# Expert tokens in units of 64, two units of different experts side by side in TensorE's columns

**Profile.** One profiled execution on the slowest core, in us unless ns is written; L12 is line 12 of the kernel. 1 busy time (PEld: TensorE's weight loads), 2 busy tenths in 40 slices (PEclk: granted clock), 3 DMA queues, 4 the chain that ended last, 5 costly groups with the idle time before them and its releaser, 6 DMA issues.

```text
span 361.5 us, 7512 instructions
## 1 busy us (share of the span) xinstructions
PE 342.5 (95%) x1861; PEld 202.1 (56%) x1862; DVE 219.8 (61%) x852; ACT 167.8 (46%) x490; POOL 57.5 (16%) x76
## 2 busy tenths in 40 slices
PE   8699999999999999999999858999999999999983
PEld 3457576657666666777777324544544544544531
DVE  4999999999999824565567881243343343343340
ACT  3968879887988795443442300231121131121120
POOL 1300000000000039000000067522111122111121
PEclk9999999999999999999999996999999999999998
DMA  7914970000000005801001599950100000000000
GB/s 231 358 60 167 386 262 0 0 0 0 0 0 0 0 2 197 329 31 58 29 29 61 150 392 303 404 121 11 56 20 29 3 29 20 30 27 29 3 0 3
DMA packets 16417, 34.60 MB, mean 96 GB/s; under 512 B 1878, under 2 KB 2682, under 8 KB 16270
## 3 DMA queue, kind: packets, MB, share of 16 engines
q1 hardware_dynamic: 13278, 26.50, 20.5%
q0 software_dynamic: 2976, 7.68, 6.6%
q10 hardware_dynamic: 144, 0.20, 0.3%
HBM read 29.17 MB, written 7.09 MB: 100 GB/s over the span
## 4 chain that ended last, share of the span: by engine, by line
PE 50%; issue 30%; POOL 11%; DVE 2%; POOLq 1%; ACT 0%; DVEq 0%
PE bankA L1201 12%; PE bankA L1138 11%; PE bankC L1182 10%; PE bankB L1163 9%; POOL mid L445 5%; POOL result L454 4%; POOL taker L411 2%; PE bankR L1121 2%; PE bankA L1262 2%; PE bankT L1227 1%; PE bankT L1149 1%; PE bankR L1235 1%; PE bankA L1101 1%; PE bankB L1243 0%; POOLq L141 0%
## 5 line engine op out<-in xcount | busy, mean ns | idle before, releaser
L731 DVE TENSOR_SCALAR ring<-tabs,lists 128x280 bf16<-128x280 f16 x330 | 79.5, 285 | 1.2
L486 ACT ACTIVATE ring<-tabs,lane_half 128x128 bf16<-128x128 f16 x208 | 65.8, 395 | 0.0
L1365 PE MATMUL bankB<-w_sb,xT 128*128 x136 | 64.4, 619 | 0.9 <-ACT xT L626 0.8
L1374 PE MATMUL bankA<-w_sb,part 128*128 x136 | 61.3, 593 | 1.3 <-ACT part L633 1.3
L1201 PE MATMUL bankA<-beta,lhs 128*128 128x512 f32 x200 | 51.7, 402 | 0.0
L1138 PE MATMUL bankA<-ring 128*128 128x280 bf16 (+27 forms) x603 | 45.9, 228 | 0.0
L633 ACT ACTIVATE part<-bankC,b_col 128x128 f32<-128x128 f32 x68 | 19.4, 368 | 55.9 <-PE bankC L1381 55.9
L1138 PEld LDWEIGHTS bankA<-ring 128*128 128x128 bf16 x603 | 40.3, 97 | 2.9 <-issue 0.6
L1365 PEld LDWEIGHTS bankB<-w_sb,xT 128*128 128x128 f32 x136 | 25.6, 198 | 27.4 <-issue 27.4
L1201 PEld LDWEIGHTS bankA<-beta,lhs 128*128 128x128 f32 x200 | 35.8, 188 | 6.6
L1374 PEld LDWEIGHTS bankA<-w_sb,part 128*128 128x128 f32 x136 | 24.6, 190 | 26.4 <-issue 26.4
(11 more groups left out here) (162 smaller groups left out, 366.5 us busy)
## 6 DMA issues: line engine op xcount, KB each, us to landing
w_sb<-in_L_ffn_W SPq DMA_DIRECT2D x16, 1024.0 KB, 11.9
node_rows<-xrow SPq DMA_DIRECT2D x10, 257.0 KB, 3.1
xrow<-in_x SPq DMA_DIRECT2D x9, 256.0 KB, 7.1
xrow<-in_L_ffn_b SPq DMA_DIRECT2D x1, 2048.0 KB, 13.5
w_graph<-in_L_gnn_wn SPq DMA_DIRECT2D x4, 256.0 KB, 4.8
w_graph<-in_L_gnn_wc SPq DMA_DIRECT2D x1, 1024.0 KB, 6.7
tabs<-tables POOLq DMA_DIRECT2D x1, 328.5 KB, 6.8
mid<-node_rows,node_i POOLq DMA_INDIRECT x17, 8.5
```

Of the source, the lines that this page charges most:

```text
L486: last = nc.scalar.activation(ring[:, r, 0:P], iota16[:, 0:P], ACT.Sign, scale=-1.0, bias=lane_half[:, bass.ds(i * TPC + r, 1)])
L731: last = V.tensor_scalar(ring[:, r, P:OH], iota16[:, :], key[:, bass.ds(i * TPC + r, 1)], 1.0 if r in on_act else 2.0, ALU.is_equal, ALU.mult)
L1365: last = mm(bankB[:, :], xT[:, c * P:(c + 1) * P], w1_sb[:, bass.ds(e * (KC * H) + c * H, H)], start=c == 0, stop=c == KC - 1)
L1374: last = mm(bankA[0][:, :], hidT[:, c * P:(c + 1) * P], w2_sb[:, bass.ds(e * (KC * H) + c * H, H)], start=c == 0, stop=c == KC - 1)
```

**Timings so far.**

| what | value |
|---|---|
| median time | 363.64 us |
| the profiled execution: its time, its span | 363.26 us, 361.5 us |
| TensorE busy over the span, granted clock | 95%, 0.986 of full |
| TensorE busy 245 to 345 us, granted clock | 100%, 1.00 |
| VectorE, ScalarE, GpSimd busy in 285 to 305 us | 7.59, 4.41, 2.94 of 20 us |
| first index row ready (node_i), first gather issued | 209.08, 209.98 us |
| VectorE from node_i to the first xs_norm | 208.89 to 216.25 us |
| first up: start, length, granted clock of 215 to 225 us | 218.57 us, 6.76 us, 0.66 |
| second up: start, length | 226.88 us, 3.70 us |
| xs_norm, copy of h, b2 added, result on VectorE, each | 0.55, 0.69, 0.75, 0.74 us |
| last down: start, length; last store's issue | 351.94, 3.69; 356.97 us |

**Task.**

```
x = x + gnn(layernorm(x))          # alpha + mean of the neighbours' beta + bias
xt = layernorm(x)
probs = softmax(xt @ Wr + br)
G, idx = max(probs), argmax(probs)
h1 = relu(xt @ W1[idx] + b1[idx])  # 512 -> 512
y  = G * (h1 @ W2[idx] + b2[idx])  # 512 -> 512
x  = x + y
```

**Patch.** A unit is 64 slots of one expert; 1,250 tokens need at most 27 units, taken as 28. A round j works on the units 2j and 2j+1, which may belong to different experts: the even one in lanes 0 to 63, the odd one in lanes 64 to 127. There are R = 14 rounds. Each product becomes, for each of the four chunks, two matmuls with 64 stationary columns: the even unit's tokens against its expert's weights where they lie, the odd unit's tokens against a copy of its expert's weights (w1s, made by ScalarE, and w2s, made by VectorE, 128x2048 float32 each round). The relu becomes eight pieces of 64 columns, each with the bias of its unit. The b2 rows come by one gather of GpSimd a round instead of one broadcast of the whole b2 to all partitions. Tables by tile (17 entries) become tables by unit (28). VectorE's, ScalarE's and GpSimd's loops over the rounds are unrolled; TensorE's loop stays.

The diff, cut to its core:

```diff
 ROW = H + 2
-TOKT = (N - NEXP) // P + NEXP
-SLOTS = TOKT * P
+U = P // 2
+UNITS = (N - NEXP) // U + NEXP
+R = -(-UNITS // 2)
+UN = 2 * R
+SLOTS = R * P
 PAD_SRC, PAD_DST = 16384, 8192
...
     t[:, T_IOTA:T_BASE] = np.arange(WC, dtype=np.float16).view(np.float32)
-    t[:, T_SMALL:T_PAD] = np.arange(TOKT)
+    t[:, T_SMALL:T_UNIT] = np.arange(UN)
+    t[:, T_UNIT:T_PAD] = np.arange(UN).reshape(R, 2).T.reshape(-1)
     t[:, T_BASE:T_BASE + ETP] = [SB * (P * i + b) for i in range(NT) for b in BASE]
...
         xT = sb("xT", [P, KC * P], f32)
-        y_out = xrow[:, 0:H]
-        b2_b = xrow[:, NT * ROW - NEXP * H:]
+        w1s = xrow[:, 0:KC * H]
+        w2s = xrow[:, KC * H:2 * KC * H]
+        b2_g = xrow[:, 2 * KC * H:2 * KC * H + 2 * H].rearrange("p (b n) -> p b n", b=2)
         hid = sb("hid", [P, H], f32)[:, :]
...
         chunk = sb("chunk", [P, SB, P], f16)
-        lane_hot = chunk[:, :, :]
+        lane_hot = chunk[:, :, 0:U]
         tabs = sb("tabs", [P, T_COLS], f32)
...
         iota8 = tabs[:, T_SMALL:T_SMALL + NEXP]
-        iota_tiles = tabs[:, T_SMALL:T_PAD]
+        iota_units = tabs[:, T_SMALL:T_UNIT]
+        unit_order = tabs[:, T_UNIT:T_PAD]
         iota16 = tabs[:, T_IOTA:T_BASE].bitcast(f16)
...
-            sp.wait_ge(s("rows_stored"), 16 * NT)
-            sp.dma_start(b2_b, b2.rearrange("e n -> (e n)").partition_broadcast(P)).then_inc(s("b2_loaded"), 16)
-            sp.wait_ge(s("y_stored"), 16 * TOKT)
+            sp.wait_ge(s("y_stored"), 16 * R)
...
             pool.wait_ge(s("nodes_ready"), 1)
-            for j in range(TOKT):
+            def gather_rows(j):
                 pool.indirect_dma_start(rows[:, j, :], None, node_rows,
...
+            def gather_b2(j):
+                wait_for(pool, s("b2_added"), j - 1)
+                pool.indirect_dma_start(b2_g[:, j % 2, :], None, b2,
+                                        bass.IndirectOffsetOnAxis(ap=exp_row[:, j:j + 1], axis=0),
+                                        bounds_check=last_exp, oob_is_err=False).then_inc(b2_got[j % 2], 16)
             def store_result(j):
-                wait_for(pool, s("took"), j)
                 pool.wait_ge(s("y_ready"), j + 1)
-                take_wait(s("took"), 1)
-                pool.indirect_dma_start(out, bass.IndirectOffsetOnAxis(ap=row_at[:, :], axis=0), y_out, None,
+                pool.indirect_dma_start(out, bass.IndirectOffsetOnAxis(ap=out_i[:, j:j + 1], axis=0), y_out, None,
                                         bounds_check=last_node, oob_is_err=False).then_inc(s("y_stored"), 16)
-            store_result(0)
-            with pool.Fori(1, TOKT) as j:
+            for j in range(AHEAD):
+                gather_rows(j)
+            pool.wait_ge(s("exp_rows"), 2)
+            for j in range(2):
+                gather_b2(j)
+            for j in range(AHEAD, R):
+                gather_rows(j)
+            for j in range(R):
                 store_result(j)
+                if j + 2 < R:
+                    gather_b2(j + 2)
...
                 act.wait_ge(s("h_turned"), j + 1)
-                act.wait_ge(s("b1col_ready"), j + 1)
                 for c in range(KC):
-                    last = nc.scalar.activation(hidT[:, c * P:(c + 1) * P], bankC[:, c * P:(c + 1) * P], ACT.Relu,
-                                                bias=b1_col[:, c:c + 1])
+                    for h in range(2):
+                        at = c * P + h * U
+                        last = nc.scalar.activation(hidT[:, at:at + U], bankC[:, at:at + U], ACT.Relu,
+                                                    bias=b1_sel[:, 2 * j + h, c:c + 1])
                 last.then_inc(s("hT_ready"), 1)
+            def w1_copy(j):
+                e = act.value_load(exp_i[0:1, 2 * j + 1:2 * j + 2], min_val=0, max_val=NEXP - 1)
+                wait_for(act, s("h_done"), j)
+                nc.scalar.copy(w1s, w1_sb[:, bass.ds(e * (KC * H), KC * H)]).then_inc(s("w1s_ready"), 1)
+            act.wait_ge(s("rows_stored"), 16 * NT)
+            act.wait_ge(s("w1_loaded"), 16 * NEXP)
+            act.wait_ge(s("experts_ready"), 1)
+            w1_copy(0)
             xs_evac(0)
-            with act.Fori(0, TOKT - 1) as j:
+            act.wait_ge(s("b1_ready"), 2)
+            for j in range(R - 1):
                 xs_evac(j + 1)
+                w1_copy(j + 1)
                 relu(j)
-            relu(TOKT - 1)
+            relu(R - 1)
...
             dve.wait_ge(s("ranked"), NT)
-            tiled = ch.mark(V.tensor_scalar(tiles_i[:, :], bankC[:, P:P + NEXP], P / 2 - 0.5, 1.0 / P, ALU.add, ALU.mult))
+            tiled = ch.mark(V.tensor_scalar(tiles_i[:, :], bankC[:, P:P + NEXP], U / 2 - 0.5, 1.0 / U, ALU.add, ALU.mult))
             ranked = rank_of(NT - 1, NT)
...
             ch.link(V.tensor_tensor(slot_tile[:, :], slot_tile[:, :], rank_tile[:, :], ALU.add))
-            sh = [P, NT, TOKT]
-            ch.link(V.tensor_tensor(tile_hot[:, :, :], iota_tiles.unsqueeze(1).broadcast_to(sh),
+            sh = [P, NT, UN]
+            ch.link(V.tensor_tensor(tile_hot[:, :, :], unit_order.unsqueeze(1).broadcast_to(sh),
                                     slot_tile[:, :].unsqueeze(2).broadcast_to(sh), ALU.is_equal))
...
             dve.wait_ge(s("at_slots"), 1)
-            V.tensor_scalar(node_i[:, :], bankC[:, 2 * P:2 * P + TOKT], 1.0, 0.0, ALU.subtract,
+            V.tensor_scalar(node_i[:, :], bankC[:, 2 * P:2 * P + R], 1.0, 0.0, ALU.subtract,
                             ALU.max).then_inc(s("nodes_ready"), 1)
-            V.tensor_scalar(empty[:, :], bankC[:, 2 * P:2 * P + TOKT], 0.0, float(SLOTS), ALU.is_equal, ALU.mult)
+            V.tensor_scalar(empty[:, :], bankC[:, 2 * P:2 * P + R], 0.0, float(SLOTS), ALU.is_equal, ALU.mult)
             dve.wait_ge(s("nodes_ready"), 1)
...
-            ft = [P, TOKT, NEXP]
+            ft = [P, UN, NEXP]
             ch.link(V.tensor_tensor(tiles_to[:, :], first_slot[:, :], tiles_i[:, :], ALU.add))
-            ch.link(V.tensor_tensor(past[:, :, :], iota_tiles.unsqueeze(2).broadcast_to(ft),
+            ch.link(V.tensor_tensor(past[:, :, :], iota_units.unsqueeze(2).broadcast_to(ft),
                                     tiles_to[:, :].unsqueeze(1).broadcast_to(ft), ALU.is_ge))
...
             V.tensor_copy(exp_i[:, :], exp_f[:, :]).then_inc(s("experts_ready"), 1)
+            for h in range(2):
+                V.tensor_copy(exp_row[h * U:(h + 1) * U, :],
+                              exp_f[h * U:(h + 1) * U, :].rearrange("p (j t) -> p t j", t=2)[:, h, :]
+                              ).then_inc(s("exp_rows"), 1)
             ch.link(V.tensor_tensor(exp_hot[:, :, :], iota8.unsqueeze(1).broadcast_to(ft),
...
             b1v = b1T[:, :].rearrange("p (e c) -> p c e", c=KC)
-            assert TOKT * NEXP <= H
+            assert UN * NEXP <= H
             for c in range(KC):
-                prod = (bias_b, part)[c % 2][:, 0:TOKT * NEXP].rearrange("p (j e) -> p j e", e=NEXP)
+                prod = (bias_b, part)[c % 2][:, 0:UN * NEXP].rearrange("p (j e) -> p j e", e=NEXP)
                 ch.link(V.tensor_tensor(prod, exp_hot[:, :, :], b1v[:, c:c + 1, :].broadcast_to(ft), ALU.mult))
                 last = V.tensor_reduce(b1_sel[:, :, c:c + 1].squeeze(2), prod, AX, ALU.add)
-            ch.link(last)
+            last.then_inc(s("b1_ready"), 1)
+            dve.wait_ge(s("b1_ready"), 2)
...
                 wait_for(dve, s("xs_turned"), j)
-                r = rows[:, bass.ds(j, 1), :].squeeze(1)
+                r = rows[:, j, :]
                 V.tensor_scalar(xn[:, :], r[:, 0:H], r[:, H:H + 1], r[:, H + 1:H + 2], ALU.subtract,
...
                 V.tensor_copy(hid, bankB[:, :]).then_inc(s("h_out"), 1)
-                wait_for(dve, s("hT_ready"), j)
-                V.tensor_copy(b1_col[:, :], b1_sel[:, bass.ds(j, 1), :].squeeze(1)).then_inc(s("b1col_ready"), 1)
...
-                e = dve.value_load(exp_i[0:1, bass.ds(j, 1)], min_val=0, max_val=NEXP - 1)
-                r = rows[:, bass.ds(j, 1), 0:H].squeeze(1)
-                V.scalar_tensor_tensor(r, b2_b[:, bass.ds(e * H, H)], gate_s[:, bass.ds(j, 1)], r, ALU.mult,
+                dve.wait_ge(b2_got[j % 2], 16 * (j // 2 + 1))
+                r = rows[:, j, 0:H]
+                V.scalar_tensor_tensor(r, b2_g[:, j % 2, :], gate_s[:, j:j + 1], r, ALU.mult,
                                        ALU.add).then_inc(s("b2_added"), 1)
...
                 wait_for(dve, s("y_stored"), j * 16)
-                r = rows[:, bass.ds(j, 1), :].squeeze(1)
-                V.tensor_copy(row_at[:, :], out_i[:, bass.ds(j, 1)])
-                V.scalar_tensor_tensor(y_out, bankA[0][:, :], gate_s[:, bass.ds(j, 1)], r[:, 0:H], ALU.mult,
+                V.scalar_tensor_tensor(y_out, bankA[0][:, :], gate_s[:, j:j + 1], rows[:, j, 0:H], ALU.mult,
                                        ALU.add).then_inc(s("y_ready"), 1)
+            def w2_copy(j):
```

(122 more changed lines are left out.)

**After the run.** Faster: a run takes 3.3% less time than it did.

The changed kernel takes 351.69 us (median of 4 runs, 350.16 to 352.01), against 363.38 us for the kernel before (4 runs): a ratio of 0.9671, 95% interval 0.9636 to 0.9706, or 3.3% less. The profiled executions have spans of 350.1 and 361.5 us. Beside the last of the runs further down, one execution of the kernel before took 371.91 us at a granted clock of 0.944, where all other executions here had 0.976 or more; it was in a slower state of the chip and is left out.

What follows compares the result with a forecast made beforehand. The prediction took TensorE to pace the expert stage. It summed 363.6 - 23.2 + 2.8 + 1.7 + 2.4 + 1.1 - 0.4 = 348.0 us and said 349, range 344 to 360 us.

Steps and rivals of the forecast that it cites:

- Three rounds fall away: Expert stage on TensorE: three fewer rounds of a 128-token tile, 7.75 us each, save 23.2 us.
- The halves stream at the same time: TensorE's products: 64-column matmuls overlap, so doubling them costs nothing; read from the router's eight 32-column matmuls in 0.36 us.
- Imperfect overlap: TensorE's rounds: an allowance of 0.2 us a round, 14 rounds, adds 2.8 us.
- The copies are hidden in a steady round: Weight copies, 1.6 us on ScalarE and about 2 us on VectorE, fit in those engines' slack.
- The second up waits 1.7 us for its copy: Start of the expert stage: the second product waits for its weight copy, adding about 1.7 us.
- VectorE's larger tables: Ahead of the first product: tables growing from 17 to 28 entries add about 2.4 us.
- The longer relu: End of the kernel: the relu is longer by about 1.1 us.
- the helper ahead of the store: End of the kernel: this helper goes, giving 0.4 us back.

Runs made afterwards that it cites:

- the last of the runs further down: Changed kernel with each product's four even-unit matmuls first, then its four odd-unit ones: 401.78 us, ratio 1.1059 to the kernel before.

**Why the prediction was nearly right, and where it was not.**

The main cause of the outcome: the number of rounds falls from 17 to 14, and a round, though it has twice the matmuls, lasts 8.34 us instead of 7.75, because the matmuls of the two units run at the same time on the two halves of the columns. Between the second and the last up this is 12 rounds in 100.10 us instead of 15 in 116.27, 16.17 us less; 4.8 us of the span are given back ahead of and behind that stretch, 1.4 of which lie in the graph part and are scatter, and the median fell from 363.38 to 351.69 us. That the overlap carries it is shown by the run in which each product's even matmuls come first and its odd ones after: with half of the overlap gone the round took 11.88 us and the kernel 401.78 us.

The prediction was 349 us, range 344 to 360. One term of the sum was far off, and some others in part. That the total came within 2.7 us is in part luck: the term for the overlap alone was 5.5 us short, and a first up 1.3 us shorter than before, which was not in the sum, and tables that cost 0.5 us less than forecast gave some of it back. Its steps:

- Three rounds fall away, at 7.75 us each 23.2 us. Right: products of full width in the changed kernel (14 rounds, the odd unit's expert left out) have a round of 7.74 us, and took 345.47 us beside 364.76 for the kernel before, 19.3 us less; what the change costs at the two ends is still in that time.
- The halves stream at the same time, read from the router's eight 32-column matmuls in 0.36 us. Right: the odd one starts 0.01 us after the even one, and pairs follow at 0.43 us. Two tiles of 64 columns over 512 elements thus overlap like the router's short ones.
- Imperfect overlap costs 0.2 us a round, 2.8 us in all. This is the term that was mis-sized: it is 0.59 us a round, 14 x 0.59 = 8.3 us, and not for the reason given, since inside a product the overlap is complete. It is paid where the array goes from halves to the full width or back, 0.30 us for each product with its two changes. One tiny full-width matmul put into the middle of each product made the round 0.53 us longer and the kernel 359.85 us; the same matmul on 64 columns made it 0.10 us longer, and 354.7 us; there the changed kernel would take 352.8 us, scaled by the kernel before. The router's rows had held part of this: its four chunks, each two matmuls, lie side by side, and two matmuls over 128 elements are about 2 x 0.11 = 0.22 us at the pace of the turns (four in 0.44 us). So by this estimate some 0.14 of its 0.36 us were not streaming, near the 0.10 + 0.05 us that the changed kernel pays from the first pair to the full-width matmul behind the last. The rows were read as proof of the overlap and not for their remainder.
- The copies are hidden in a steady round. Right: with the weights copied in the first round only, and one column in each later one, the round stayed at 8.34 us. Their lengths were off both ways, 1.90 us on ScalarE against 1.6 (a straight line through the two lengths that it was drawn from gives 1.45), 1.23 us on VectorE against 2.
- The second up waits 1.7 us for its copy. Right: it waited 1.76 us.
- VectorE's larger tables delay the first up by 2.4 us. They do, but by some 1.9: 1.72 us from the first index row to the first xs_norm and about 0.2 us ahead of it (1.57 - 1.38).
- The longer relu costs 1.1 us at the end, and the helper ahead of the store gives 0.4 back. TensorE waited 1.99 us for the last relu, against 1.32 before, so the longer relu cost 0.67 us and not 1.1, and from the last result's vector operation to the store's issue there are 0.28 us instead of 0.44; together 0.5 us instead of 0.7.

Three smaller things were not in the sum. The first is the first up, which took 5.28 us to the turns behind it instead of 6.60. Ahead of it TensorE stood idle, for 3.56 us before and 2.12 us after; the warming matmuls had ended at 213.62 us before and only at 218.10 us after. The first turns in TensorE's timeline, before and after:

```profile
217.19 0.63 PE L1355 MATMUL bankT<-tabs,xn 128*128 128x128 f32 x4 [3.56 <-DVE xn L1027]
...
220.22 0.63 PE L1404 MATMUL bankT<-tabs,xn 128*128 128x128 f32 x4 [2.12 <-DVE xn L1074]
```

Its granted clock then fell, to 0.53 in 218.5 to 225.2 us before and 0.68 in 221.7 to 227 us after, means between its levels of 1.2 and 2.4 GHz. Part of this is scatter too: the first up took 5.23 us in the run with full-width products, 5.71 in the one without the later copies and 5.98 in the one with the 64-column matmul put in. The second is the last store: from its issue to the end of the span there are 5.12 us instead of 4.53, and 5.1 to 5.2 us in all five other runs that have the change, so this is no scatter. The store now takes its row numbers from a column of the table instead of from a copy in a tile of its own; no run separates this from the rest, and the cause stays open. The third is the graph part, which was 1.38 us later in this execution, within what it varies by (202.2 to 204.2 us for the start of the router's last group in the other runs).

TensorE's weight loads fit the reading of the change of shape. Timeline of the weight loads in the kernel before, the first of a group of turns and the three behind it:

```profile
291.94 0.14 PEld L1355 LDWEIGHTS bankT<-tabs,xn 128*128 128x128 f32 x1 [0.24 <-issue]
292.37 0.36 PEld L1355 LDWEIGHTS bankT<-tabs,xn 128*128 128x128 f32 x3 [0.29 <-issue]
```

There the first load starts 0.43 us ahead of the turns' first matmul (292.37 us), behind the product's last one. After, loads and matmuls of the turns start together, at 292.41 us: the first load no longer hides behind the last pair. The Trainium skill, page TensorEngine Tiling (Array Packing), section Tiling Modes, Key Properties, says "Mode switching requires drain", and that this holds for a change of the mode, not of the tile alone. The runs agree: a round became 0.53 us longer by two tiny full-width matmuls (four changes), and 0.10 us by two of 64 columns. How much of a seam is the drain itself and how much the load that waits for it was not separated.

**What to carry to other kernels.**

When TensorE is bound by matmuls whose tiles are padded, packing two half-filled ones side by side in its columns is worth it, if the two halves alternate in the program; the same matmuls grouped by half lost more than the change had won. Count the places where the array changes between full width and halves and charge each pair of changes 0.2 to 0.3 us (here 0.22 for an inserted matmul, less what its 64-column twin cost, and 0.30 around four turns), and look for it in existing rows: a short group of narrow matmuls that takes longer than its streaming may hold part of that price already. Part of what fewer rounds win is paid back at the two ends, where copies and larger tables have nothing to hide behind.

**What the runs showed of the hardware.**

- Two matmuls of 64 columns with different weights and different moving data, 128x512 float32, start 0.01 us apart, and a pair takes 0.43 us, as one of 128 columns does. Two streams read at once cost nothing that the rows show.
- A change between full width and halves and back costs 0.2 to 0.3 us. A full-width matmul of eight columns of moving data put into a product cost 0.27 us (0.53 / 2), its twin on 64 stationary columns 0.05, so the changes are 0.22; around four turns they are 0.30.
- TensorE looks past a matmul that waits for its half of the columns, but not far. With eight for one half and then eight for the other, the ninth started with four of the first half's begun or finished and a fifth starting, ahead of three that stand before it. The Trainium skill, page TensorE: Matmul & The Clock Gate, Part 3, section The mechanism, says that matmuls start and end strictly in program order; the starts at 293.91 us (ninth) and 294.33 us (sixth) differ from that, and the measurement decides. The length of the round does so too: 11.88 us, where starts in program order would have made at least 8.34 + 2 x 7 x 0.43 = 14.4 us, an estimate from the step of 0.43 us. What the profile gives as a matmul's end is modelled and says nothing here.
